# A four-stage graph network: more scatter groups trail behind the second edge stage, and VectorE adds more of the biases

**Profile.** One profiled execution on the slowest core, in us unless ns is written; L12 is line 12 of the kernel. 1 busy time (PEld: TensorE's weight loads), 2 busy tenths in 40 slices (PEclk: granted clock), 3 DMA queues, 4 the chain that ended last, 5 costly groups with the idle time before them and its releaser, 6 DMA issues. The chain is left out here.

```text
span 4233.1 us, 69768 instructions
## 1 busy us (share of the span) xinstructions
PE 3095.1 (73%) x17579; PEld 2526.4 (60%) x17579; DVE 2868.3 (68%) x12346; ACT 2175.5 (51%) x4662; POOL 2789.4 (66%) x2322
## 2 busy tenths in 40 slices
PE   1554334347776778869999999979998587775799
PEld 1543333236665455545666666669998576664698
DVE  3876666468886999966555555456666688865577
ACT  1432222224443788865444444446665455542798
POOL 6777777867787654237777777723344788887443
PEclk8676666567676999999999999989999788976899
DMA  8444444467776887645666666667776233333786
GB/s 329 97 91 91 91 91 90 75 181 204 199 193 156 211 229 211 218 149 127 150 150 150 149 149 147 148 182 245 245 244 191 45 42 43 43 42 34 230 272 232
DMA packets 440753, 652.93 MB, mean 154 GB/s; under 512 B 75786, under 2 KB 229534, under 8 KB 439288
## 3 DMA queue, kind: packets, MB, share of 16 engines
q1 hardware_dynamic: 282344, 468.85, 33.9%
q0 software_dynamic: 156800, 154.58, 23.7%
q10 hardware_dynamic: 1296, 26.16, 1.5%
HBM read 364.71 MB, written 284.62 MB: 153 GB/s over the span
## 5 line engine op out<-in xcount | busy, mean ns | idle before, releaser
L748 POOL DMA_INDIRECT sums<-edges_total,edges_scatter_to x784 | 1262.9, 1611 | 365.0 <-issue 236.0
L155 DVE BATCH_NORM_STATS2 edges_stats<-edges_rows 128x6 f32<-128x128 f32 x980 | 214.6, 281 | 541.5 <-DMA edges_rows<-in_x,dst_index 256.4
L915 PE MATMUL edges_p_tail<-edges_msg,edges_equal 128*128 128x256 f32 (+1 forms) x1960 | 400.9, 370 | 116.2 <-ACT edges_msg L1908 64.1
L205 ACT ACTIVATE edges_rows<-edges_rows,edges_shift,edges_rstd 128x128 f32<-128x128 f32 x980 | 391.5, 480 | 170.6 <-DVE edges_shift L191 111.3
L734 POOL DMA_INDIRECT edges_rows<-sums,src_index x392 | 386.5, 986 | 138.3 <-issue 115.6
L915 PEld LDWEIGHTS edges_p_tail<-edges_msg,edges_equal 128*128 128x128 f32 x1960 | 354.9, 228 | 200.3 <-issue 97.0
L1043 PE MATMUL edges_p_turned<-ident,edges_rows 128*128 128x128 f32 x196 | 54.0, 430 | 483.0 <-ACT edges_rows L205 483.0
L2221 POOL DMA_INDIRECT dst_rows_ahead<-sums,dst_index x196 | 186.0, 949 | 322.2 <-SPq L2206 271.9
L1043 PEld LDWEIGHTS edges_p_turned<-ident,edges_rows 128*128 128x128 f32 x196 | 34.6, 214 | 492.2 <-ACT edges_rows L205 492.2
L734 POOL DMA_INDIRECT edges_rows<-x,src_index x196 | 189.7, 968 | 75.9 <-issue 58.3
L734 POOL DMA_INDIRECT edges_rows<-in_x,src_index x196 | 189.2, 966 | 72.7 <-issue 70.0
(11 more groups left out here) (304 smaller groups left out, 8735.6 us busy)
## 6 DMA issues: line engine op xcount, KB each, us to landing
sums<-zeros SPq DMA_DIRECT2D x192, 264.0 KB
nodes_t<-sums SPq DMA_DIRECT2D x98, 512.0 KB, 3.6
sums<-late_first_zeros ACTq DMA_DIRECT2D x9, 2838.0 KB, 36.3
sums<-zeros SPq DMA_DIRECT2D x192, 133.0 KB
sums<-zeros SPq DMA_DIRECT2D x192, 132.0 KB
edges_t<-sums SPq DMA_DIRECT2D x98, 258.0 KB, 4.1
nodes_t<-sums SPq DMA_DIRECT2D x98, 258.0 KB, 2.9
edges_t<-sums SPq DMA_DIRECT2D x98, 256.0 KB, 2.9
```

Of the source, the lines that this page charges most:

```text
L155: ins = dve.bn_stats(stats[:, k, :], x)
L205: ins = act.activation(x, x, ACT.Relu, bias=w.shift[:, k:k + 1], scale=w.rstd[:, k:k + 1])
L748: pool.indirect_dma_start(table[:, :], bass.IndirectOffsetOnAxis(ap=s.to[:, at, j:j + 1], axis=0), s.total[:, at, j, :], None, compute_op= ...
L915: ins = pe.matmul(to(j), pairs(s.equal[:, b % 2, :], k)[:, j * P:(j + 1) * P], messages(k), start=(k == j), stop=(k == J - 1))
```

**Starting point.**

- median of 3 runs: 4235.42 us (4228.67 to 4243.67)
- profiled execution: 4234.84 us, span 4233.1 us
- VectorE (DVE) busy: 2868.3 us (68%)
- GpSimd (POOL) busy: 2789.4 us (66%)
- TensorE (PE) busy: 3095.1 us (73%)
- second edge stage, first to last `added`: 922.0 to 1362.6 us
- its node stage, first to last `x` (L1332): 1368.7 to 1852.0 us
- GpSimd's first bias addition (L1520): 1634.1 us

**Reference program.**

```python
h = relu(layernorm(x))
e = (edge_feat @ We1 + be1) @ We2 + be2
msg = relu(e + h[src])
pooled = segment_sum(msg, dst, num_segments=50000)
h = (1.0 + eps) * h + pooled
h = relu(bn(h @ Wm1 + bm1)) @ Wm2 + bm2
x = x + bn(h)
```

**Modification.**

`TOTALS` goes from 24 to 32, and the share of scatters issued within the edge stage from 1/2 to 18/49 of the gather groups. The room for eight more slots of totals comes from three overlays: the node stage's `done` lies in the edge stage's `x_rows`, its `base` in the gathered rows (128 of 129 columns), and `log` in `seed`, with the wait that protects it moved ahead of the logarithm. `BIAS_ON_VECTOR` goes from 46 to 60, so GpSimd adds 38 instead of 52.

```diff
@@ pool_edges
         if layer == 1:
-            due = scattered < (grp - 2) // 2
+            due = scattered < (grp - 2) * (EDGE_GROUPS - TOTALS + 1) // EDGE_GROUPS
         else:
             due = grp >= lead
@@
-TOTALS = 24
-BIAS_ON_VECTOR = 46
+TOTALS = 32
+BIAS_ON_VECTOR = 60
@@ edges1_nodes1
-        done = sb("done", [P, RING, J, D])
-        base = sb("base", [P, RING, J, D])
+        done = x_rows
+        base = s.rows[0][:, :, :, 0:D]
...
-        log = sb("log_var", [P, QUAD * J])
         seed = sb("root_seed", [P, QUAD * J])
+        log = seed
...
                     act.wait_ge(var_ready, batch + 1)
+                    if batch >= 1:
+                        act.wait_ge(root_steps, 3 * batch)
                     act.activation(log[:, 0:n * J], var[:, half, 0:n * J], ACT.Ln).then_inc(log_ready, 1)
                     act.wait_ge(log_ready, batch + 1)
-                    if batch >= 1:
-                        act.wait_ge(root_steps, 3 * batch)
                     act.activation(seed[:, 0:n * J], log[:, 0:n * J], ACT.Exp, scale=-0.5).then_inc(seeded, 1)
```

**Effect.** New time over old: 0.990, so faster.

| | before | changed |
|---|---|---|
| median | 4235.88 us | 4194.17 us (4189.20 to 4197.51) |
| ratio to before | | 0.990, 95% interval 0.9879 to 0.9921 |
| span of the profiled execution | 4233.1 us | 4189.7 us |
| edge stage, first to last `added` (L1266) | 440.6 us | 389.0 us |
| node stage, first to last addition of the output (L1426) | 481.7 us | 492.7 us |

The changed kernel is 41.7 us faster. In the traces the span is 43.4 us shorter: 51.6 us come out of the edge stage, 11.0 go back in the node stage behind it, and the small rest (-1.2 us ahead of the edge stage, +0.3 between the two, -1.9 behind the node stage) lies outside both.

A forecast was written before the change was run, and what follows sets the result against it. The prediction took GpSimd and VectorE as both near full in the second edge stage; -55 (edge) + 4 (additions) + 12 (stall) made about -39 us, discounted to -33: 4202 us, range 4182 to 4232.

The forecast's parts named there:

- 45 us from the share: Second edge stage: fewer scatters on GpSimd cut a group from 9.18 to 8.2 us; 49 groups save about 45 us.
- 10 from the slot waits: Second edge stage: last groups need 17 scattered groups, not 25, so about 10 us of VectorE's slot wait goes.
- The period of 8.2 us a group: Second edge stage: time taken for one group of edges after the change, 8.2 us instead of 9.18.
- +4 us for 14 more additions on VectorE: Node stage: fourteen more bias additions on VectorE, 0.67 us each or 9 us together, cost about 4 us.
- +12 us for the stall: Node stage: VectorE's wait for GpSimd's first bias (group 60) grows from 2.0 to about 14 us behind trailing scatters.
- The sum, -39 us, cut to -33 for doubt about the edge rate: Whole kernel: -55 + 4 + 12, about -39 us, discounted to -33 because the edge rate was unproven.
- The overlays and the earlier wait for the root cost nothing: Shared buffers and moved wait: no visible cost, as those buffers are idle by then, in order on the same engines.
- The case for slower, with a stall of 40 us: VectorE keeps 9 us an edge group, scatters slow to 12.5 us, group 60 stalls 40 us: 4250 us; slower 0.07.

The follow-up runs named there:

- run 91: Not a label of a run: part of the phrase "let VectorE run 91% busy instead of 80%", VectorE's busy share of the edge stage in the changed kernel.

**Why the prediction was right.**

The main cause: **in the second edge stage GpSimd, which issues both the gathers and the scatters, was the bound, and six scatter groups fewer ahead of the last gather let VectorE run 91% busy instead of 80%.** (108 scatters, 27 groups, follow the last gather in the trace of before and 132, 33 groups, in that of the changed kernel, so 22 and 16 of the 49 stand ahead of it.) Before, GpSimd's 275 indirect DMAs took 332.91 of 418 us, with 0.30 us between two of them, which adds up to 415 us. A group of edges took 9.18 us. With the share at 18/49 it takes 8.10 us, and VectorE's wait for gathers falls from 27 to 1.9 us. Three runs show that it is GpSimd's time, and that the share frees most of it. With the 32 slots but the old share the stage took 429.8 us between first and last addition, against 440.6 before and 389.0 in the changed kernel. With the new share and small memsets on GpSimd of about 1.3 us a group, which move nothing in memory, it took 443.5. And with the new share but the old split of the biases it kept its 389.3.

Point by point:

- **The edge stage: 45 us from the share and 10 from the slot waits, 55 in all.** Measured 40.8 and 10.8, 51.6 in all. The period of 8.2 us a group was a guess, a little above VectorE's busy time (7.4 us) and GpSimd's (8.0 us); it was 8.10. (The 7.6 us for four scatters was slightly low: in this stage of before they took 1.64 us each and the gap, 7.8 us for four.) But the two terms overlap. The 45 us go from 9.18 us a group down to 8.2, and the 9.18 hold the slot waits already: with the room alone a group took 429.8 / 48 = 8.95. A period of 8.2 would have given 393.6 us between first and last addition, 47 us saved in all and not 55. That the sum came near 51.6 is in part luck: counting the slot waits twice added about 8 us to it, and a period 0.1 us too long took some 5 off.
- **The node stage: +4 us for 14 more additions on VectorE.** Between groups 10 and 40 of the kernel before, with these additions, a group takes (1605.5 - 1450.3) / 30 = 5.17 us, and between 65 and 90, without, (1855.8 - 1733.2) / 25 = 4.90. So an addition costs 0.27 us of time, not its own 0.68, and 14 cost 3.8 us. VectorE had slack for the rest. Four more, 64 instead of 60, cost about 1 us, the same rate: without any stall the stage took 481.5 us with 64 and 480.8 with 60.
- **The node stage: +12 us for the stall.** This term was too large by the row it was read from: the wait grew by 7.7 us, from 2.0 to 9.7. The prediction had the trailing scatters begin 20 us before the node stage and take 375; they began 25.5 us before it (1291.0 against 1316.5) and took 371.1. So GpSimd came at 345.6 us into the stage instead of 355, and VectorE wanted it at 338 (it stopped at 1654.4) instead of 342. The begin differs between kernels with the same 132 trailing scatters, from 19.3 us before the node stage (with the memsets on GpSimd) to 29.6 (with 46 biases on VectorE), so a stall of this size cannot be forecast to a few us.
- **But the price of a stall is more than the wait in the row, before as well.** The node stage grew by 11.0 us and not by 3.8 + 7.7 = 11.5. In the kernel before the change-over from VectorE to GpSimd cost 4 to 5 us for a recorded wait of 2.0, and with it removed (60 biases on VectorE and nothing else changed) the stage was 0.9 us shorter in spite of 14 more additions, which makes 4.7. In the changed kernel it cost about 12.5 us for 9.7: groups 59 and 61 were 22.9 us apart, and 10.4 with 64 biases on VectorE. The two errors, the change-over of before taken at 2.0 and the new one at the bare wait, nearly cancel.
- **The sum, -39 us, cut to -33 for doubt about the edge rate.** Measured -41.7. Here too errors cancelled: the edge stage saved 3.4 us less than the 55, and the node stage gave back 11.0 us, not 16. The cut was not needed: the rate came out within 0.1 us of GpSimd's own 8.0. But no row of before showed that VectorE would keep up with it.
- **The overlays and the earlier wait for the root cost nothing.** No wait on them shows: ScalarE, where the wait was moved, never stops for the root's steps in the node stage, and VectorE's wait for the root's seed is 0.3 us before and after.
- **The case for slower, with a stall of 40 us.** It needed VectorE to keep 9 us a group and scatters at 12.5 us; they were 8.10 and 11.3. Node traffic does slow the scatters, but a stall also relieves them: when the node stage stood for 66 us, with the new share and only 46 biases on VectorE, the scatters it waited for came at 10.0 us a group instead of 11.2. That kernel was slower than before, 4248.05 us, though its edge stage had the whole gain.

So the two halves of the change belong together. The room and the share without the move of the biases made the kernel 0.35% slower, the move alone 0.13% faster, just beyond the noise (0.9987, 0.9975 to 0.9998), the room alone nothing measurable (0.9993), and all together 1.0% faster. The scatters taken out of the edge stage are still GpSimd's work. They cost nothing behind it only as long as VectorE does not need GpSimd before they are out. The room is worth more than the 10.8 us that it freed alone, because it lets the share fall: with 24 slots the last edge group waits for 25 scatter groups, with 32 for 17, and only 16 now stand ahead of the last gather. The lower share was not run with 24 slots. With the line drawn at 64 groups instead of 60 that wait vanished and the kernel took 4182.79 us.

**What to carry to other kernels.**

When an engine both feeds a stage and drains it, add up its instructions and the fixed gap between them: if that fills the stretch, moving drain work behind the stage is worth its full time until the next engine's own chain is the limit (here six groups of 7.8 us, 47 us in all, gave 40.8). Then look for the first place where anything waits for that engine again: it works in program order, and the moved work decides when it gets there. Work that is split by count between two engines has to be split anew, and a gain upstream that does not also bring that point forward is given back there, as the room alone showed (in its trace 10.8 us gained in the edge stage and 16.2 lost in the node stage, as the trailing scatters also took 5 us longer than before).

**What the runs showed of the hardware.**

- A GpSimd addition can slow VectorE. As GpSimd ran three bias additions back to back (4.27 us), VectorE's multiplication beside them took 2.25 us; the next one took 0.68. Both read two tensors in SBUF. The Trainium skill, SBUF — State Buffer, section "Who interferes with whom", says that a VectorE instruction with two SBUF inputs contends with a GpSimd instruction that reads SBUF; the traces agree (2.25 against 0.68 us). The long multiplication stands once in the node stage of each of the five traces in which VectorE had to wait for GpSimd's first bias, and in neither of the two without that wait. That this is a part of what a change-over costs beyond its wait is my reading; no run took it away alone.
- Scatters that each wait for the one before took 11.2 us a group beside a stage that moved 221 GB/s, and 10.0 us while that stage stood. A stall that waits for these scatters shortens itself a little.
- Indirect DMAs of one kind stood 0.30 us apart on GpSimd in over nine of ten cases, gathers and scatters alike. With a gather of 1.0 us and a scatter of about 1.6 that gap is a fifth of the engine's time and belongs in every sum.
